# A bidirectional Mamba block with a mixture of experts: state copies to ScalarE, one table product to VectorE, and new step tables

## The chip, the core and the metric

The kernel runs on one core of a Trainium2 chip. Its engines each have an instruction stream of their own: TensorE (PE) multiplies and transposes, with weight loads (PEld) shown beside it, VectorE (DVE) runs the scans and most products, ScalarE (ACT) the exponentials and copies out of PSUM, GpSimd (POOL) products in SBUF and the indirect transfers, SyncE (SP) issues most transfers. They meet at semaphores only. The metric is the device time of one execution in microseconds.

## What is computed

`x` has 4 sequences of 1024 tokens with 256 features. It is normalized without scale or shift (`xn`), and the result is `x` plus two branches of `xn`:

```
# 1. Mamba, forward and on the flipped sequence (E = 512, N = 16), sum of both
xi, z = split(xn @ in_w)
xi    = silu(causal_conv4(xi) + conv_b)
dt, Bm, Cm = split(xi @ xproj_w)
delta = softplus(dt @ dt_w + dt_b);  A = -exp(A_log)
h = exp(delta_t * A) * h + (delta_t * xi_t) * B_t      # per channel and state
y_t = sum_n h * C_t
out = ((y + xi * Dp) * silu(z)) @ out_w
# 2. mixture of experts: layernorm, top 2 of 8, 1280 slots for an expert
gu = rows @ w12[e];  h = silu(gate) * up;  y = h @ w3[e]
out[token] += weight * y
```

## The kernel before

The scan is cut into 4 sequences (batches) x 4 units x 4 quarters `q`, 64 iterations numbered g = 0 to 63. A unit is one direction over one half of the sequence; units 0 and 1 are the forward halves, 2 and 3 the backward ones. Odd units go on from the end state of the unit before, held in the tile `state`. In an iteration the states of one quarter (4 of 16, for the 4 blocks of 128 channels) are scanned over 512 tokens: 16 steps, numbered s = 0 to 15.

At each step ScalarE makes the decay `ps_a` = exp(delta * A) (L1062), GpSimd has made the inputs `bm` for two steps at a time (L740), VectorE scans into `hy` (L1815), TensorE transposes four blocks of an earlier scan into `ps_hT` (L1439), and VectorE adds it, weighted by C, to the output (L1828). The transposes of step 12 thus begin with the scan of step 11's end, as those of step 0 begin with one some steps back.

Beside these steps each iteration carries three pieces of other work, one part at each step: the next unit's tile (the prologue part `pro`: `xi_in` L1223, convolution `conv_taps` L1242, `proj` L1252, `v` L1263, softplus on ScalarE L877 to L886, delta on VectorE L1710), the last unit's tile (the epilogue part `epi`: z L1291, turn L1311, output projection L1319, out L914), and two groups of 160 expert slots (gate and up L1349, down L1362, `slots` L1331, products on VectorE L1737 and GpSimd L660). Iterations 0 to 3 have no epilogue part, 60 to 63 no prologue part.

Where each part stands is written out by hand in four tables, `PE_AT`, `ACT_AT`, `DVE_AT` and `POOL_AT`. A number is the step at which the part is issued on that engine, relative to the iteration that it belongs to: a negative one is in the iteration before, 16 and above in the one behind. `due()` looks up which iteration a number means at a step. Each engine's `iteration()` first issues its own step (decay, transposes, scan, product) and then goes through the list of parts. No scheduler moves anything.

Two small copies stand on GpSimd: `save` (L698) keeps the last column of each state's scan in `state`, four an iteration, and `move_halo` (L634) keeps the last three columns of a tile for the next convolution.

In front of the loop stands a straight prologue: statistics and normalization of 32 token tiles, the router, the table of slots, and the first unit's four tiles, in an order written out for each engine (`stats`, `inverse_root`, `hits`, `make_table` on VectorE, `root`, `normed`, `turned`, `first_conv` and so on on ScalarE, `load_x`, `load_expert`, `store_turned`, `store_rows`, `store_b` on SyncE's queue). In `hits` (L1655) VectorE compares each group's expert row with the slots, in 16 turns, and forms one of two products (L1678); GpSimd forms the other, `weights` (L683), and TensorE adds both up in `add_rows_of` (L1198).

Of the kernel before, what the change touches and what calls it, by code (L numbers as in the profile page):

```python
# [78 lines left out]
PE_AT = dict(zlast=3, xi=-6, conv=(-1, 0), proj=3, v=6, c=5, y=17, z=8, turn=13, out=(15, 15), slots=1,  # L79
             gate=(7, 9, 12, 14), up=(7, 11, 14, 15), down=(18, 18, 20, 20), rows=22)  # L80
ACT_AT = dict(zlast=4, xi=-5, conv=(-3, 0), tanh=1, proj=5, c=6, abs=7, softplus=7, log=8, y=20, z=9, turn=13,
              out=16, slots=5, gate=(9, 10, 13, 15), half=(9, 10, 13, 15), down=22, rows=23, third=9, logset=3)
DVE_AT = dict(zlast=5, u2=2, delta=7, z=9, up=(8, 12, 14, 16))
POOL_AT = dict(halo=3, du=(5, 7), gated=6, hidden=(5, 7, 8, 9), gather=-6, accum=9, scatter=12)


def mixed_block(nc, x, ln_g, ln_b, routerT, w12T, w3T, mamba, const, out):

    ctx = ExitStack()
    with ctx:  # L90
# [1830 lines left out]
```

## Time and profile before

| | us |
|---|---|
| Runs | 2352.62, 2346.94, 2351.19 |
| Median of the runs | 2351.19 |
| Profiled execution | 2345.65 |
| Its span | 2343.9 |
| First scan in it | 136.26 |

Busy time of an engine counts instructions that compute; a wait on a semaphore isn't busy. The idle time in front of an instruction is put down to what released it. Windows that begin at the first scan of an iteration let one read a single stage: iterations 0 to 3 (136.26 to 268.00), 16 to 19 and 20 to 23 (677.31 to 813.42 and 813.42 to 950.70), 59 to 62 (2151.90 to 2285.60).

### The profile page before, as it was taken

What the parts mean: (1) busy time and instruction counts of PE and PEld (TensorE: products, weight loads), DVE (VectorE), ACT (ScalarE), POOL (GpSimd) and SP (SyncE); (2) the same over time, 40 slices, a digit from 0 to 9 for tenths busy, and PEclk for the clock granted to TensorE, in tenths of its full rate; (3) what the DMA queues carried; (4) which work ended last, traced back from release to release, by engine and by line L of the source; (5) the groups of instructions that cost most, each with busy time, mean ns of one, the idle gap of its engine ahead of it and who ended that gap; (6) DMA issues with size and microseconds to landing.
All of it is one profiled execution on the core that took longest, in us unless ns stands there. A gap on an engine that the chain in (4) does not pass through costs nothing.

```text
span 2343.9 us, 59357 instructions
## 1 busy us (share of the span) xinstructions
PE 2207.3 (94%) x16272; PEld 2029.2 (87%) x16272; DVE 2185.2 (93%) x2921; ACT 1641.6 (70%) x3169; POOL 2009.6 (86%) x1624
## 2 busy tenths in 40 slices
PE   6878999999999999999999999999999999999887
PEld 6768898889889988988988998898898889889776
DVE  7969999999999999999989999999999999999996
ACT  6567777777777777777767777777777777777553
POOL 0268899999999998999888999899989989999985
PEclk8889999999999999999999999999999999999999
DMA  7531222223222322323222232223223232211311
GB/s 225 191 105 51 73 71 66 55 53 104 52 67 70 86 51 51 91 52 80 70 66 55 52 105 55 67 70 84 49 52 91 55 80 71 63 42 36 91 41 20
DMA packets 115319, 170.48 MB, mean 73 GB/s; under 512 B 26994, under 2 KB 102770, under 8 KB 106804
## 3 DMA queue, kind: packets, MB, share of 16 engines
q1 hardware_dynamic: 87412, 138.07, 17.7%
q0 software_dynamic: 27648, 29.38, 9.0%
q8 instruction: 110, 1.80, 0.3%
q14 instruction: 149, 1.22, 0.2%
HBM read 137.63 MB, written 33.96 MB: 73 GB/s over the span
## 4 chain that ended last, share of the span: by engine, by line
PE 47%; DVE 17%; issue 15%; POOL 10%; ACT 4%; DVEq 1%; ACTq 1%; POOLq 0%; DMA 0%
PE ps_m L1349 12%; PE ps_hT L1439 11%; DVE hy L1815 10%; PE ps_m L1362 8%; POOL bm L740 6%; PE ps_x L1242 6%; DVE hy L1828 4%; PE ps_q L1319 4%; PE ps_q L1278 2%; PE ps_x L1252 2%; DVE tg L1737 1%; POOL out L716 1%; ACT ps_a L1062 1%; PE ps_q L1311 1%; ACT th L886 1%
## 5 line engine op out<-in xcount | busy, mean ns | idle before, releaser
L1828 DVE SCALAR_TENSOR_TENSOR hy<-ps_hT,c_t,hy 128x512 f32<-128x512 f32 x1024 | 749.4, 732 | 44.5 <-PE ps_hT L1439 43.4
L740 POOL TENSOR_TENSOR bm<-duT,big 128x1024 f32<-128x1024 f32 x256 | 665.2, 2600 | 12.9 <-DVE hy L1815 8.4
L740 POOL TENSOR_TENSOR bm<-big 128x1024 f32<-128x1024 f32 x256 | 662.5, 2588 | 6.7 <-DVE hy L1815 3.3
L1439 PE MATMUL ps_hT<-cst,hy 128*128 128x128 f32 x4096 | 627.8, 276 | 38.4 <-DVE hy L1815 35.6
L1349 PE MATMUL ps_m<-xbT,wmoe 128*128 128x160 f32 x4096 | 624.1, 300 | 10.4 <-ACT gs L935 5.7
L1815 DVE TENSOR_TENSOR_SCAN hy<-ps_a,state,bm 128x512 f32<-128x512 f32 x480 | 613.6, 1278 | 3.1 <-ACT ps_a L1062 1.3
L1815 DVE TENSOR_TENSOR_SCAN hy<-ps_a,bm 128x512 f32<-128x512 f32 x480 | 584.6, 1218 | 18.5 <-ACT ps_a L1062 11.6
L1349 PEld LDWEIGHTS ps_m<-xbT,wmoe 128*128 128x128 f32 x4096 | 573.2, 190 | 17.3 <-issue 12.8
L1439 PEld LDWEIGHTS ps_hT<-cst,hy 128*128 128x128 f32 x4096 | 477.3, 141 | 114.6 <-issue 79.2
L1062 ACT ACTIVATE ps_a<-big,negA 128x512 f32<-128x512 f32 x480 | 327.7, 691 | 96.3 <-DVE hy L1815 94.0
L1062 ACT ACTIVATE ps_a<-dT,negA 128x512 f32<-128x512 f32 x480 | 327.3, 691 | 59.9 <-DVE hy L1815 55.5
L1362 PE MATMUL ps_m<-hm,wmoe 128*128 128x160 f32 x2048 | 300.3, 299 | 1.9 <-POOL hm L660 1.9
L660 POOL TENSOR_TENSOR hm<-tg,gs 128x320 f32<-128x320 f32 x256 | 284.0, 1109 | 15.0 <-DVE tg L1737 6.7
L1362 PEld LDWEIGHTS ps_m<-hm,wmoe 128*128 128x128 f32 x2048 | 282.1, 190 | 2.7 <-POOL hm L660 2.6
L716 POOL DMA_INDIRECT out<-ybr,to_row x128 | 190.3, 1487 | 75.1 <-issue 67.7
L1242 PE MATMUL ps_x<-xi,taps 128*128 128x128 f32 x1488 | 189.0, 278 | 7.0 <-ACT ps_x L846 7.0
L1242 PEld LDWEIGHTS ps_x<-xi,taps 128*128 128x128 f32 x1488 | 179.8, 194 | 7.8 <-ACT ps_x L846 7.0
L929 ACT ACTIVATE tg<-ps_m 128x320 f32<-128x320 f32 x256 | 113.1, 442 | 102.0 <-PE ps_m L1349 100.8
L698 POOL COPY state<-hy 128x4 f32<-128x4 f32 (+1 forms) x256 | 107.6, 420 | 75.6 <-DVE hy L1815 75.6
L854 ACT ACTIVATE th<-ps_x 128x512 f32<-128x512 f32 x62 | 37.0, 597 | 180.8 <-PE ps_x L1242 180.7
L706 POOL DMA_INDIRECT xbr<-xf_d,from_row x128 | 124.0, 968 | 41.1 <-issue 34.5
L1291 PE MATMUL ps_q<-in_w,xnE 128*128 128x512 f32 x240 | 117.0, 610 | 29.5 <-issue 29.5
(193 smaller groups left out, 2982.8 us busy)
## 6 DMA issues: line engine op xcount, KB each, us to landing
big<-bT_d SPq DMA_DIRECT2D x64, 1024.0 KB, 4.9
wmoe<-in_w12T SPq DMA_DIRECT2D x64, 256.0 KB, 3.5
wmoe<-in_w3T SPq DMA_DIRECT2D x64, 128.0 KB, 3.4
xnP<-xnT_d SPq DMA_DIRECT2D x64, 128.0 KB, 4.5
xnE<-xnT_d SPq DMA_DIRECT2D x60, 128.0 KB, 2.1
out<-ygT POOLq DMA_DIRECT2D x60, 128.0 KB, 3.2
taps<-taps_d SPq DMA_DIRECT2D x8, 768.0 KB, 4.5
big<-in_x SPq DMA_DIRECT2D x8, 512.0 KB, 6.0
```

The source lines that it names most:

```text
L660: eng.tensor_tensor(hm[:, 2 * i:2 * i + 2, :].rearrange("p f c -> p (f c)"), tu[i % 2][:], gs[i % 2][:], ALU.mult).then_inc(hm_done, 1)
L706: eng.indirect_dma_start(xbr[:, j, :], None, xf_d, bass.IndirectOffsetOnAxis(ap=from_row[:, j, 0:1], axis=0)).then_inc(xb_in, 16)
L716: eng.indirect_dma_start(out, bass.IndirectOffsetOnAxis(ap=to_row[:, j, 0:1], axis=0), ybr[:, j * D:(j + 1) * D], None, bounds_check=TOKEN ...
L740: eng.tensor_tensor(bm[j % 2][:], duT[it.uu % 2][:, 2 * half:2 * half + 2, :], bbc[:, bass.ds(it.q % 2, 1), n, :].broadcast_to([P, 2, H]), ...
L1062: eng.activation((ps_x if third else ps_a[s % 2])[:, :], dT[it.uu % 2][:, e, :], ACT.Exp, scale=negA[DIR[it.uu]][:, bass.ds(it.q * NPI + n ...
L1242: ins = eng.matmul(x[:, e * P:(e + 1) * P], taps[:, e * HALO + k, :], xi[:, e, off:off + P], start=False, stop=(k == HALO - 1), skip_group ...
L1291: ins = eng.matmul(ps_q[:, :], xnE[:, k, :], in_w[d][:, k, E:2 * E], start=(k == 0), stop=(k == KD - 1))
L1349: ins = eng.matmul(ps_m[up][:, f * CH:(f + 1) * CH], w12[w][:, k, c0:c0 + P], xbT[:, k, :], start=(k == 0), stop=(k == KD - 1))
L1362: ins = eng.matmul(ps_m[0][:, k * CH:(k + 1) * CH], w3[w][:, f, k * P:(k + 1) * P], hm[:, f, :], start=(f == 0), stop=(f == FB - 1))
L1439: ins = eng.transpose(ps_hT[tt % 2][:, e * P:(e + 1) * P], h[n % 2][:, e, tt * P:(tt + 1) * P], ident)
L1815: eng.tensor_tensor_scan(h[n % 2][:, e, flip], ex_of(s)[:, flip], bm[s // 2 % 2][:, e % 2, flip], init, ALU.mult, ALU.add)\
L1828: eng.scalar_tensor_tensor(out=y[par][:, tt, :], in0=ps_hT[tt % 2][:, :], scalar=c_t[par][:, tt, bass.ds(it.q * NPI + n, 1)], in1=y[par][: ...
```

## The change

It has five parts. The state copies and the halo copy go from GpSimd to ScalarE, with steps of their own in `ACT_AT` (`save`, `halo`). In `hits` both products are on VectorE, GpSimd's `weights` is gone, and one semaphore, `s_addend`, stands for two. The second unit's first tile has its `xi` and both halves of its convolution bias, `next_xi` and `next_conv`, in the prologue, and the first iteration leaves them out (`begun`). The four step tables have other numbers. The prologue's order is another on SyncE, TensorE, ScalarE and VectorE. The computation is the same.

```
-PE_AT = dict(zlast=3, xi=-6, conv=(-1, 0), proj=3, v=6, c=5, y=17, z=8, turn=13, out=(15, 15), slots=1,
-             gate=(7, 9, 12, 14), up=(7, 11, 14, 15), down=(18, 18, 20, 20), rows=22)
-ACT_AT = dict(zlast=4, xi=-5, conv=(-3, 0), tanh=1, proj=5, c=6, abs=7, softplus=7, log=8, y=20, z=9, turn=13,
-              out=16, slots=5, gate=(9, 10, 13, 15), half=(9, 10, 13, 15), down=22, rows=23, third=9, logset=3)
-DVE_AT = dict(zlast=5, u2=2, delta=7, z=9, up=(8, 12, 14, 16))
-POOL_AT = dict(halo=3, du=(5, 7), gated=6, hidden=(5, 7, 8, 9), gather=-6, accum=9, scatter=12)
+PE_AT = dict(zlast=6, xi=-6, conv=(-1, 0), proj=3, v=6, c=4, y=17, z=9, turn=13, out=(14, 15), slots=0,
+             gate=(7, 10, 11, 12), up=(7, 11, 13, 14), down=(19, 19, 20, 20), rows=22)
+ACT_AT = dict(halo=1, save=(6, 10, 13, 17), zlast=7, xi=-5, conv=(-4, -1), tanh=1, proj=5, c=6, abs=7,
+              softplus=7, log=8, y=19, z=9, turn=14, out=15, slots=3, gate=(9, 11, 12, 15),
+              half=(9, 10, 12, 16), down=22, rows=23, third=8, logset=3)
+DVE_AT = dict(zlast=7, u2=1, delta=7, z=9, up=(8, 11, 13, 15))
+POOL_AT = dict(halo=3, du=(5, 6), gated=6, hidden=(5, 7, 7, 9), gather=-6, accum=9, scatter=12)
...
+                eng.activation(state[:, bass.ds(it.q * NPI + n, 1), :].rearrange("p a e -> p (a e)"),
+                               h[n % 2][:, :, col:col + 1].rearrange("p e a -> p (e a)"), ACT.Copy).then_inc(saved, 1)
...
+                eng.activation(dst, src, ACT.Copy).then_inc(halo, 1)
...
+                    eng.tensor_tensor(to_add[n % 2][:, :, 0:SR], hit[n % 2], per_token(token1[:, t0:t0 + TG], SR), ALU.mult)
+                    eng.tensor_tensor(to_add[n % 2][:, :, SR:2 * SR], hit[n % 2], per_token(wt[:, k, t0:t0 + TG], SR),
+                                      ALU.mult).then_inc(s_addend, 1)
...
             load_x(1)
             load_x(2)
             load_x(3)
+            load_w(0)
             load_router()
-            load_w(0)
+            load_expert(0)
             load_x(4)
+            load_x(5)
             store_turned(0)
-            load_x(5)
+            load_expert(1)
+            load_x(6)
+            load_expert(2)
+            load_x(7)
             store_turned(1)
...
-            load_expert(6)
+            store_rows(6)
+            store_rows(7)
             store_table()
-            store_rows(6)
-            load_expert(7)
-            store_rows(7)
             store_b(0, 3, 3)
...
             first_softplus(3)
-            first_c(2)
+            next_xi()
+            next_conv(0)
             first_c(3)
+            next_conv(1)
             make_negA(1)
             y_init(0, 3, 3, None)
...
+            first_u2(3)
             delta(0, 2, 2, sp0)
-            first_u2(3)
             make_table()
             du_first(2)
             keep_halo(3)
+            make_diag(1)
             delta(0, 3, 3, sp0)
```

The orders of instructions below are from the programs, not from a trace. A row is one or more like instructions in a row; two matmuls that add into one result count once.

TensorE before, from the turn of step 11 to that of step 15 and the first half of the next convolution (`ps_hT` transposed states, `ps_m` gate and up, `ps_q` the epilogue's turn and output projection, `ps_x` taps):

```order
L1439 MATMUL ps_hT<-cst,hy 128x128 x4
L1349 MATMUL ps_m<-xbT,wmoe 128x160 x4
L1439 MATMUL ps_hT<-cst,hy 128x128 x4
L1349 MATMUL ps_m<-xbT,wmoe 128x160 x4
L1439 MATMUL ps_hT<-cst,hy 128x128 x4
L1311 MATMUL ps_q<-cst,sz 128x128 x4
L1439 MATMUL ps_hT<-cst,hy 128x128 x4
L1349 MATMUL ps_m<-xbT,wmoe 128x160 x8
L1439 MATMUL ps_hT<-cst,hy 128x128 x4
L1319 MATMUL ps_q<-out_w,ygT 128x256 x4
L1349 MATMUL ps_m<-xbT,wmoe 128x160 x4
L1242 MATMUL ps_x<-xi,taps 128x128 x6
```

The same place on TensorE after the change:

```order
L1442 MATMUL ps_hT<-cst,hy 128x128 x4
L1351 MATMUL ps_m<-xbT,wmoe 128x160 x8
L1442 MATMUL ps_hT<-cst,hy 128x128 x4
L1351 MATMUL ps_m<-xbT,wmoe 128x160 x4
L1442 MATMUL ps_hT<-cst,hy 128x128 x4
L1313 MATMUL ps_q<-cst,sz 128x128 x4
L1351 MATMUL ps_m<-xbT,wmoe 128x160 x4
L1442 MATMUL ps_hT<-cst,hy 128x128 x4
L1321 MATMUL ps_q<-out_w,ygT 128x256 x2
L1351 MATMUL ps_m<-xbT,wmoe 128x160 x4
L1442 MATMUL ps_hT<-cst,hy 128x128 x4
L1321 MATMUL ps_q<-out_w,ygT 128x256 x2
```

Of the five groups of gate and up matmuls from step 11 on, one stood ahead of the turn of step 12 and four behind it; two stand ahead of it now and three behind. The output projection, whole at step 15 before, stands half in step 14 and half in step 15.

ScalarE before, from the decay of step 14 to the first of the next iteration (`ps_a` decays, `tg` and `gs` gate, `ps_x` convolution, `ygT` from L914 the output tile):

```order
L1062 ACTIVATE ps_a<-big,negA 128x512 x2
L929 ACTIVATE tg<-ps_m 128x320
L935 ACTIVATE gs<-ps_m 128x320
L1062 ACTIVATE ps_a<-big,negA 128x512
L846 ACTIVATE ps_x<-ps_x,cv_b,cv_w 128x128 x2
L914 ACTIVATE ygT<-ps_q 128x256
L1062 ACTIVATE ps_a<-big,negA 128x512
L854 ACTIVATE th<-ps_x 128x512
```

The same place on ScalarE after the change:

```order
L1054 ACTIVATE ps_a<-big,negA 128x512
L879 ACTIVATE ygT<-ps_q 128x512
L1054 ACTIVATE ps_a<-big,negA 128x512
L898 ACTIVATE tg<-ps_m 128x320
L815 ACTIVATE ps_x<-ps_x,cv_b,cv_w 128x128 x2
L883 ACTIVATE ygT<-ps_q 128x256
L1054 ACTIVATE ps_a<-big,negA 128x512
L904 ACTIVATE gs<-ps_m 128x320
L1054 ACTIVATE ps_a<-big,negA 128x512
L1036 ACTIVATE state<-hy 128x4
L1044 ACTIVATE xi<-xi 128x4x3
L823 ACTIVATE th<-ps_x 128x512
```

The output tile's copy stood behind decay 0 and stands ahead of it now; the state's last copy and the halo's stand behind decay 1.

ScalarE at the prologue's end, before, from the last tile's logarithm (`sz`) on:

```order
L886 ACTIVATE sz<-sz 128x512
L870 ACTIVATE c_t<-ps_x 128x16
L870 ACTIVATE c_t<-ps_a 128x16
L955 ACT_TABLE_LOAD
L955 ACTIVATE negA<-negA 128x64
L957 ACTIVATE negA<-negA 128x64
L893 ACTIVATE hy<-ps_q 128x512
L838 ACTIVATE xi<-ps_x 128x4x128
L846 ACTIVATE ps_x<-ps_x,cv_b,cv_w 128x128 x2
L1062 ACTIVATE ps_a<-dT,negA 128x512
L846 ACTIVATE ps_x<-ps_x,cv_b,cv_w 128x128 x2
L1062 ACTIVATE ps_a<-dT,negA 128x512
```

The same place after the change:

```order
L855 ACTIVATE sz<-sz 128x512
L807 ACTIVATE xi<-ps_x 128x4x128
L815 ACTIVATE ps_x<-ps_x,cv_b,cv_w 128x128 x2
L839 ACTIVATE c_t<-ps_a 128x16
L815 ACTIVATE ps_x<-ps_x,cv_b,cv_w 128x128 x2
L924 ACT_TABLE_LOAD
L924 ACTIVATE negA<-negA 128x64
L926 ACTIVATE negA<-negA 128x64
L862 ACTIVATE hy<-ps_q 128x512
L1054 ACTIVATE ps_a<-dT,negA 128x512 x2
```

The next unit's `xi` and both pairs of `ps_x` stood behind the constants and around the first decay; they stand ahead of the constants now, and the two decays follow one another.

## Rows read from the trace of the kernel before

**Rows 1.** The page, part 1: busy time, share of the span, instructions.

```profile
PE 2207.3 (94%) x16272; PEld 2029.2 (87%) x16272; DVE 2185.2 (93%) x2921; ACT 1641.6 (70%) x3169; POOL 2009.6 (86%) x1624
```

**Rows 2.** Windows: length, busy of PE, PEld, DVE, ACT, POOL; clock, DMA, GB/s.

```profile
136.26:268.00 131.74, 115.35 (x876) 108.44 (x877) 122.94 (x147) 92.73 (x179) 110.89 (x90) 0.97 0.24 71
677.31:813.42 136.11, 133.16 (x998) 122.74 (x997) 128.59 (x157) 99.48 (x193) 125.07 (x102) 1.00 0.27 71
813.42:950.70 137.28, 133.18 (x999) 122.77 (x999) 132.16 (x158) 99.42 (x193) 125.00 (x101) 1.00 0.25 65
2151.90:2285.60 133.70, 115.86 (x808) 101.85 (x807) 129.60 (x155) 75.97 (x144) 120.65 (x93) 1.00 0.24 60
```

**Rows 3.** Waits: who waits for whom, us in total, times, longest.

```profile
DVE hy L1828 <- PE ps_hT L1439: 43.4, 89, 1.6
...
PE ps_hT L1439 <- DVE hy L1815: 35.6, 65, 2.6
...
PE ps_q L1291 <- issue: 29.5, 56, 0.8
DVE big L1710 <- ACT th L886: 25.5, 31, 0.9
```

**Rows 4.** The chain of waits, 800 to 905: start, length, what.

```profile
804.87 0.65 PE ps_hT L1439 x4
805.53 1.09 PE ps_m L1349 x8
806.61 0.44 PE ps_hT L1439 x4
...
810.58 1.73 PE ps_q L1319 x8
```

**Rows 5.** Timelines of ScalarE, VectorE, TensorE: start, length, instruction, idle before, releaser.

```profile
812.43 0.38 ACT L914 ACTIVATE ygT<-ps_q 128x256 f32<-128x256 f32 x1 [0.22 <-PE ps_q L1319]
...
813.42 1.27 DVE L1815 TENSOR_TENSOR_SCAN hy<-ps_a,state,bm 128x512 f32<-128x512 f32 x1
...
826.54 1.15 PE L1263 MATMUL ps_q<-dtb,dt_w 17*128 17x128 f32 x8
...
830.54 0.69 DVE L1710 SCALAR_TENSOR_TENSOR dT<-ps_q,th 128x512 f32<-128x512 f32 x1 [0.67 <-ACT th L886]
...
837.64 1.28 DVE L1815 TENSOR_TENSOR_SCAN hy<-ps_a,state,bm 128x512 f32<-128x512 f32 x1
...
839.04 0.65 PE L1439 MATMUL ps_hT<-cst,hy 128*128 128x128 f32 x4 [0.49 <-DVE hy L1815]
```

**Rows 6.** Page and groups by shape: count, busy, mean ns, idle before, releaser.

```profile
L698 POOL COPY state<-hy 128x4 f32<-128x4 f32 (+1 forms) x256 | 107.6, 420 | 75.6 <-DVE hy L1815 75.6
...
L870 ACT ACTIVATE c_t<-ps_x 128x16 f32<-128x16 f32 x36 | 6.6, 184 | 6.3 <-PE ps_x L1269 5.9
...
L846 ACT ACTIVATE ps_x<-ps_x,cv_b,cv_w 128x128 f32<-128x128 f32 x248 | 95.8, 427 | 0.2
```

**Rows 7.** Timeline of ScalarE at the load of the logarithm's table.

```profile
818.52 1.28 ACT L1110 ACT_TABLE_LOAD   x1
819.82 0.69 ACT L1062 ACTIVATE ps_a<-big,negA 128x512 f32<-128x512 f32 x1
```

**Rows 8.** Timelines of the prologue: VectorE's products, SyncE's store, the first steps.

```profile
58.20 0.49 DVE L1678 TENSOR_TENSOR hm<-tg,wmoe 128x320 f32<-128x320 f32 x1
...
99.28 1.04 DVE L1678 TENSOR_TENSOR hm<-tg,wmoe 128x320 f32<-128x320 f32 x1
...
123.94 0.43 SPq L464 DMA_DIRECT2D bT_d<-dtb  x1
...
128.01 0.69 DVE L1710 SCALAR_TENSOR_TENSOR dT<-ps_q,sz 128x512 f32<-128x512 f32 x1 [6.50 <-ACT sz L886]
...
133.04 4.64 POOL L740 TENSOR_TENSOR bm<-duT,big 128x1024 f32<-128x1024 f32 x2 [1.32 <-DMA big<-bT_d]
...
142.81 1.22 DVE L1815 TENSOR_TENSOR_SCAN hy<-ps_a,bm 128x512 f32<-128x512 f32 x1 [4.01 <-ACT ps_a L1062]
```

More of the change, by code:

```diff
@@ L336, in due, with begun @@
             return (before, now, after)[1 - step // STEPS] if step % STEPS == s else None
+        def begun(it):
+            return isinstance(it.g, int) and it.g == 0
         def first_g(b, uu):
@@ L627, in zero_halo @@
                 eng.memset(xi[:, :, 0:HALO] if d == 0 else xi[:, :, P:P + HALO], 0.0).then_inc(halo0, 1)
-            def move_halo(d, ps):
-                held(tap, ps + 1)
-                tail, head = xi[:, :, P:P + HALO], xi[:, :, 0:HALO]
-                src, dst = (tail, head) if d == 0 else (head, tail)
-                eng.tensor_copy(dst, src).then_inc(halo, 1)
             def make_du(uu, q, ps, i):
@@ L749, in iteration @@
                         product(now, j)
-                    if j == 0 and before:
-                        save(before, NPI - 1)
-                    if j in (3, 5, 7) and now:
-                        save(now, (j - 3) // 2)
                     near = [2 * j, before, now, after]
@@ L1071, in iteration @@
                     near = [s, before, now, after]
+                    for n, step in enumerate(ACT_AT["save"]):
+                        it = due(step, *near)
+                        if it:
+                            save(it, n)
                     it = due(ACT_AT["slots"], *near)
@@ L1091, in iteration @@
                         y_init((it.uu + 1) % UNITS, it.q, it.g + TT, it.g - TT if it.epi else None)
+                    it = due(ACT_AT["halo"], *near)
+                    if it and it.pro:
+                        move_halo(DIR[(it.uu + 1) % UNITS], it.g + TT)
                     it = due(ACT_AT["xi"], *near)
-                    if it and it.pro:
+                    if it and it.pro and not begun(it):
                         xi_out(DIR[(it.uu + 1) % UNITS], it.g + TT)
@@ L1096, in iteration @@
                         it = due(step, *near)
-                        if it and it.pro:
+                        if it and it.pro and not begun(it):
                             conv_now(DIR[(it.uu + 1) % UNITS], it.g + TT, i)
@@ L1491, in iteration @@
                     it = due(PE_AT["xi"], *near)
-                    if it and it.pro:
-                        first = isinstance(it.g, int) and it.g == 0
-                        xi_in(DIR[(it.uu + 1) % UNITS], it.g + TT,
-                              None if first else it.g * 16 + (ACT_AT["third"] + 1 + SCAN0 - 16))
+                    if it and it.pro and not begun(it):
+                        xi_in(DIR[(it.uu + 1) % UNITS], it.g + TT, it.g * 16 + (ACT_AT["third"] + 1 + SCAN0 - 16))
                     for i, step in enumerate(PE_AT["conv"]):
@@ L1756, in _ @@
             stats(0, 1)
-            fold_router()
             inverse_root(0, 1, 1)
@@ L1775, in _ @@
             first_u2(1)
+            delta(0, 0, 0, sp0)
             keep_halo(1)
-            delta(0, 0, 0, sp0)
             inverse_root(1, 2, 5)
@@ L1780, in _ @@
             du_first(0)
+            keep_halo(2)
             place(1)
```

199 lines of the change are left out of this document (93 added, 106 removed).

## The prediction

> **What bounds the kernel now.** I read the page's busy shares first, then busy times by stretch, then the list of waits, then the chain of waits through one steady iteration, and last each engine's order of time. The page has TensorE at 94%, VectorE at 93%, GpSimd at 86% and ScalarE at 70% of the span of 2343.9 us [rows 1]. So two engines stand near full, and the question is which one sets the period. By stretch, each of the two middle rows being four iterations: a unit of even number takes 136.11/4 = 34.03 us an iteration, one of odd number 137.28/4 = 34.32, mean 34.17. TensorE works 133.17/4 = 33.29 of it, VectorE 32.15 or 33.04 [rows 2]. The granted clock is 1.00 there, so no clock is to be won. The first four iterations, which have no epilogue part, take 131.74/4 = 32.94 each, and the last four, without a prologue part, 33.4; VectorE is the fullest there, in the last four with GpSimd next to it [rows 2].
>
> Neither engine is full, so a loop through both sets the period. The waits name its links: VectorE waits at the addition for TensorE's transposes (43.4 us in all), VectorE's delta waits for ScalarE's logarithm (25.5 in one of the two kinds of unit), TensorE waits for scans (35.6), and its z product stands 29.5 us behind delta, by "issue" [rows 3]. One closed turn: TensorE starts turning states of scan 12 at 804.87, works without a gap through gates, output, taps and projection, and ends `v` at 827.69: 22.82 us [rows 4, 5]. ScalarE then runs absolute value, exponential, a decay, logarithm until delta starts at 830.54: 2.85. VectorE goes from delta to the end of scan 11 at 838.92: 8.38. At 839.04 TensorE turns again: 0.12. Sum 34.17, the mean period [rows 5].
>
> **The change, part by part.** *TensorE's steps.* Whatever stands between the turn of scan 12 and `v` lengthens the loop; whatever stands between `v` and that turn is free while TensorE waits there. The new order moves one gate group of eight matmuls, 1.09 us [rows 4], to ahead of the turn of scan 12. One up group goes from step 15 to 14, within the stretch; it may wait some 0.2 for VectorE's product, since the buffers come free one step earlier, and two other moves shift about 0.1 (both my estimates, from 0.44 us a turn [rows 4]). The stretch becomes 22.82 - 1.09 + 0.30 = 22.03, the loop 22.03 + 2.85 + 8.38 + 0.12 = 33.38. TensorE's own work, unchanged, is 33.29 [rows 2], so the loop nearly meets it: 34.17 - 33.38 = 0.79 an iteration. With the loop's slack gone altogether it is 34.17 - 33.30 = 0.87; if two engines so nearly equal still trade waits, as 33.7 for a period would mean, 0.47. z moved to step 9 stands behind a turn whose scan is past delta, and the wait of 29.5/56 = 0.53 [rows 3] fills with work; it is part of the same loop and isn't counted twice. The same holds for VectorE's wait at the addition of step 0 (43.4 over 89 waits), which loses the output projection ahead of it: half of that now stands in step 14.
>
> *Copies on ScalarE.* GpSimd loses four state copies an iteration, 0.42 each, and their wait for scans, 75.6/256 = 0.30: 4 x 0.72 = 2.9 us [rows 6], and the short halo copy, which I don't count. In the steady part GpSimd isn't on the loop, so that is worth nothing there. In the first and last four TensorE has less to do and GpSimd's 110.89 and 120.65 weigh more [rows 2]; one copy with its wait stands between its products: 8 x 0.72 = 6. ScalarE has no copy of 128x4; its smallest comparable row, 128x16, takes 0.184 [rows 6]; GpSimd's 0.42 is the other bound. I take 0.18, since a ScalarE row is nearer than another engine's. Five of them, halo with them, add 0.9 us to the 24.9 of 34 that ScalarE works [rows 2]. Queued behind each on ScalarE is the next decay, for which VectorE's scan waits; the copies are due when their scan is one or two steps past, the halo just before the tanh that already waits for the same taps, so I cost them nothing. If that cover is gone, each costs its 0.18: 0.72 an iteration at most.
>
> *Prologue.* Third scan now comes 14.8 us after delta of the fourth tile (128.01 to 142.81) [rows 8]: ScalarE first does tail, taps and constants, and the next unit's xi and taps stand behind the first decays. In the new order xi and taps come straight behind the last logarithm, ahead of everything else: xi 0.69 at most, four tap passes of 0.43, a c copy of 0.18, the load 1.28 with two short passes of about 0.2, y 0.69 at most, decay 0.69, where xi, y and the two short ones go by the nearest rows, decay and c copy [rows 6, 7]: 5.7. So scan 0 can start some 5.9 after delta's start and the third one two scans of 1.22 [rows 8] on, 8.4. Next late is GpSimd: its pair of products ends 133.04 + 4.64 = 137.68, 9.7 after delta [rows 8], and would end at 8.7 if SyncE, with the expert loads out of its way, issued the store of 123.94 a us sooner (an estimate). Then the third scan comes 8.8 after delta: 14.8 - 8.8 = 6 us. *Hits.* A turn on VectorE is 0.49 alone and 1.04 while GpSimd forms the other product [rows 8]; so two on VectorE alone cost 0.98 against 1.04, and the shorter turn gives a little, sixteen times 0.1 = 1.6. With a diagonal and other steps moved behind, the front gains about 3. Against it: SyncE now issues loads of experts ahead of the turned rows' stores, which feed the first tiles. No row prices that; I bound it between nothing and a store's landing late by as much as GpSimd's load did here, 4 us from delta's end to the product at 133.04, and take 1. -6 - 3 + 1 = -8; ends are +4, where 6 and 3 are lost to the store and the load, and -13, where 1 isn't lost, the pair comes 2 sooner and the front gains 5. Waits are moved: VectorE's wait on GpSimd's product goes, and TensorE's adding waits for VectorE alone.
>
> Sum against the profiled execution: iterations 4 to 59, 56 x 0.79 = 44; the eight at the ends 6; prologue 8: 58. 2345.65 - 58 = 2287.7. The median of the runs is 5.5 above that execution, and from it 2351.19 - 58 = 2293. I take **2290**. Bounds: 49 + 13 + 6 = 68 gives 2278, and some 12 more if the modelled ends of matmuls hide 0.2 an iteration; 26 + 6 - 4 = 28 gives 2323.
>
> **Rivals.** *Waits form again* (0.16). With VectorE at 32.6 and TensorE at 33.3 of 34.17, each order of steps has left about 0.9 of waiting; if the new one leaves 0.62 of it, the gain is 0.25 x 56 + 14 = 28, from the median near 2322. For it: both engines trade many short waits [rows 3]. Against: a whole group leaves the loop.
>
> *ScalarE blocks at the turn of the iteration, slower* (0.11). The copy of the output tile, 0.38, now stands ahead of decay 0, 0.69, where it stood behind (due 16, now 15). In the trace, 8.55 us lie between the turn of scan 12 (804.87) and scan 0 (813.42) [rows 4, 5]. TensorE's new list up to the last output matmul is 0.65 + 3 x 1.09 + 4 x 0.44 + 1.73 = 7.41 long; with 0.38 + 0.69 that is 8.48. There is no margin: each us that TensorE comes late is a us that scan 0, and all scans behind it, come late. VectorE's waits, 25.5/31 = 0.82 at delta and 43.4/89 = 0.49 at the additions [rows 3], absorb the first 0.8 or so; beyond some 0.95 late the kernel is slower than before. At 1.4 late: 56 x (1.4 - 0.82) = 32, less 15 from ends and prologue, 2351 + 17, about 2363 to 2368. For it: TensorE waits for scans, up to 2.6 at once [rows 3]. Against: such waits are in the old 8.55 too.
>
> *A table load with its drain* (0.05). At ScalarE's step 3 the copies of the slots (due 5, now 3) and y (20, now 19) now stand ahead of the table load, which leaves some 0.3 before scan 4 (my estimate from the passes' lengths). In the trace a load takes 1.28 and the next decay starts 0.02 after it, at 819.82 [rows 7]. The Trainium skill, "ScalarE: Activation LUTs", What ACT_TABLE_LOAD costs, puts a drain of about 1380 ns beside the 1283 of the load. The load agrees with it; a drain behind it does not show. As a mechanism of this kernel: a second stall as long as the load, 1.28 [rows 7], less the 0.3, makes scan 4 late by 1.0, which takes the 0.79 away and leaves the ends' gain at best: about 2349, no change.
>
> *VectorE, not TensorE, is the floor* (0.04). Weight loads fill 122.77 of 137.28 us, 89%, less than VectorE's 132.16 [rows 2]. If matmuls can close up, the floor is VectorE's mean 32.6: 56 x 1.57 = 88 and 15 more, near 2243. Against: eight gate matmuls back to back take 1.09 in the chain [rows 4], so much that the sum of such pieces fills the period. The Trainium skill, "Perfetto Trace Analysis", Identifying the Most-Contended Engine, says that matmul busy time is no measure for TensorE and weight-load share is a better one; by it, this would be the answer; the chain's rows don't agree with it so far.
>
> *Copies dear on ScalarE* (0.05): at 0.42 with cover gone for one in two, 0.3 an iteration: near 2307.
>
> **Chances.** The forecast has 0.59, by its own bounds 2270 to 2323; with the rivals faster than before, 0.16, 0.05 and 0.04, faster is 0.84; same is 0.05, slower 0.11. A difference of 0.3%, 7 us, is about what a measurement of this kernel can tell from none. The range 2266 to 2332 leaves out 0.04 below and 0.16 above.
>
> **What would show it.** Right: period of the middle iterations 33.4 in both kinds of unit; VectorE's wait at the addition of step 0 all but gone, the one at delta 0.4 to 0.6; no z wait by "issue"; five ScalarE copies an iteration of about 0.2; GpSimd below 84%; first scan near 130, third near 133. Wrong: scan 0 waiting for ScalarE's decay behind the output copy (the second rival), a period over 33.9, a first scan later than 136, copies over 0.3, or a wait behind the table load.

## The result, and the profile after

| | before, us | after, us |
|---|---|---|
| Runs | 2346.94 to 2352.62 (4) | 2316.34 to 2319.56 (4) |
| Median | 2349.35 | 2317.82 |
| Span of the profiled execution | 2343.9 | 2314.7 |

The ratio is 0.9855, 95% interval 0.984 to 0.9871: faster, by 31.5 us or 1.5%. The time lies in the range, and in the forecast's own bounds, near their upper end; the gain is about half of the 59 that was forecast.

The starts of scan 0 in the two profiled executions say where the 29.2 us between their spans went:

| Stretch | before, us | after, us | difference |
|---|---|---|---|
| start to iteration 1 | 169.27 | 165.59 | -3.7 |
| iterations 1 to 3 | 98.73 | 100.67 | +1.9 |
| iterations 4 to 59 (56) | 1917.55 | 1889.58 | -28.0 |
| iterations 60 to 62 | 100.02 | 101.78 | +1.8 |
| rest | 58.33 | 57.08 | -1.2 |

So the steady part fell from 34.24 to 33.74 us an iteration, 0.50 where 0.79 was forecast, and the iterations at the two ends became longer. The page's busy shares after, to read against [rows 1], and the first line of its chain:

```profile
PE 2215.4 (96%) x16272; PEld 2020.0 (87%) x16272; DVE 2185.4 (94%) x2937; ACT 1686.2 (73%) x3486; POOL 1951.7 (84%) x1292
...
PE 84%; DVE 7%; issue 4%; ACT 2%; POOL 2%; DMA 0%; DVEq 0%; ACTq 0%; POOLq 0%; SPq 0%
```

The chain that ended last is 84% TensorE; before, TensorE had 47% of it, VectorE 17%, "issue" 15%. The windows that answer to [rows 2] (length, then busy time of PE, PEld, DVE, ACT, POOL, clock, DMA share, GB/s):

```profile
133.40:266.30 132.90, 116.11 (x875) 109.44 (x873) 123.47 (x149) 94.89 (x197) 108.87 (x71) 0.96 0.23 69
...
669.26:803.02 133.76, 133.19 (x997) 121.95 (x995) 128.65 (x156) 102.37 (x214) 122.09 (x82) 1.00 0.27 71
803.02:939.27 136.25, 134.23 (x998) 122.00 (x997) 132.13 (x156) 102.32 (x214) 122.20 (x81) 1.00 0.26 66
...
2122.80:2257.60 134.80, 120.80 (x799) 104.40 (x798) 129.45 (x154) 78.28 (x161) 118.18 (x76) 0.96 0.23 60
```

Even units: 133.76/4 = 33.44 us, TensorE idle for 0.14 of it, so by the trace they stand at TensorE's own work. Odd units: 34.06, TensorE idle 0.5. At the end the granted clock is 0.96 where it was 1.00. The waits after, to read against [rows 3]:

```profile
ACT ygT L883 <- PE ps_q L1321: 124.6, 60, 2.8
DVE hy L1830 <- PE ps_hT L1442: 24.6, 63, 1.4
PE ps_hT L1442 <- DVE hy L1830: 23.1, 35, 2.0
DVE big L1712 <- ACT th L855: 15.8, 31, 0.8
DVE hy L1817 <- ACT ps_a L1054: 14.4, 26, 3.5
...
PE ps_q L1293 <- issue: 3.1, 14, 0.3
```

The z wait of 29.5 us is all but gone (3.1), VectorE's wait at the additions is down from 43.4 to 24.6, the one at delta from 25.5 to 15.8. Three waits have grown: ScalarE's for the output projection is 124.6 us where it was 11.7, TensorE's for an addition 23.1 where it was 2.7, and scans wait for ScalarE's decays 26 times. Before it was 10 times, 12.9 us in all, but of those only 1.4 us lay in the steady part (275 to 2130 us), where it is 9.3 now. The waits in the even unit's window (669.26 to 803.02) have one for each of its four iterations:

```profile
DVE hy L1817 <- ACT ps_a L1054: 1.4, 4, 0.6
```

These waits belong to one place, the turn of the iteration, here the one at 836.87 (timelines of TensorE, ScalarE, VectorE):

```profile
834.22 1.03 PE L1321 MATMUL ps_q<-out_w,ygT 128*128 128x256 f32 x4
...
835.38 0.38 ACT L883 ACTIVATE ygT<-ps_q 128x256 f32<-128x256 f32 x1 [2.10 <-PE ps_q L1321]
835.74 0.69 ACT L1054 ACTIVATE ps_a<-big,negA 128x512 f32<-128x512 f32 x1
...
836.87 1.28 DVE L1817 TENSOR_TENSOR_SCAN hy<-ps_a,state,bm 128x512 f32<-128x512 f32 x1 [0.32 <-issue]
```

TensorE's output projection ends at 835.25, ScalarE has waited 2.10 us for it, copies the tile, and only then makes decay 0, so VectorE's scan 0 comes 0.32 late. That is the place of the prediction's second rival. Of the 52 scans 0 of iterations 8 to 59, one started after more than 0.1 us of idle time in the trace before; in the trace after it is 42, with a median of 0.31 us.

One correction to the words ahead of the orders of instructions: a row there counts instructions, and it is the trace that shows each of these matmuls as two records, the transposes as one (eight records for the four matmuls of a gate group). Nothing in the sums hangs on it.

### The profile page after: what moved, and what is told of

It is laid out like the page before. It is cut to its first block, busy times and chain, and to the rows that moved or that the text cites. A ratio compares the mean times of both kernels' runs of the same rounds, so it can differ in the third digit from the quotient of the medians.

```text
span 2314.7 us, 59406 instructions
## 1 busy us (share of the span) xinstructions
PE 2215.4 (96%) x16272; PEld 2020.0 (87%) x16272; DVE 2185.4 (94%) x2937; ACT 1686.2 (73%) x3486; POOL 1951.7 (84%) x1292
## 4 chain that ended last, share of the span: by engine, by line
PE 84%; DVE 7%; issue 4%; ACT 2%; POOL 2%; DMA 0%; DVEq 0%; ACTq 0%; POOLq 0%; SPq 0%
PE ps_m L1351 22%; PE ps_hT L1442 18%; PE ps_m L1364 12%; PE ps_x L1244 7%; PE ps_q L1293 4%; PE ps_x L1225 4%; PE ps_q L1321 4%; PE ps_q L1265 3%; PE ps_x L1254 3%; DVE hy L1830 2%; DVE hy L1817 2%; PE ps_q L1280 2%; PE ps_m L1376 1%; PE ps_q L1313 1%; POOL bm L715 1%
## 5 line engine op out<-in xcount | busy, mean ns | idle before, releaser
L1830 DVE SCALAR_TENSOR_TENSOR hy<-ps_hT,c_t,hy 128x512 f32<-128x512 f32 x1024 | 747.3, 730 | 24.9 <-PE ps_hT L1442 24.6
L715 POOL TENSOR_TENSOR bm<-big 128x1024 f32<-128x1024 f32 x256 | 651.8, 2553 | 29.8 <-DVE hy L1817 28.3
L715 POOL TENSOR_TENSOR bm<-duT,big 128x1024 f32<-128x1024 f32 x256 | 652.8, 2557 | 24.3 <-DVE hy L1817 16.8
L1442 PE MATMUL ps_hT<-cst,hy 128*128 128x128 f32 x4096 | 608.3, 277 | 29.6 <-DVE hy L1830 23.1
L1351 PEld LDWEIGHTS ps_m<-xbT,wmoe 128*128 128x128 f32 x4096 | 570.5, 191 | 34.6 <-issue 31.5
L1442 PEld LDWEIGHTS ps_hT<-cst,hy 128*128 128x128 f32 x4096 | 469.0, 141 | 108.8 <-DVE hy L1830 73.9
L657 POOL TENSOR_TENSOR hm<-tg,gs 128x320 f32<-128x320 f32 x256 | 300.8, 1178 | 66.7 <-DVE tg L1739 66.7
L1739 DVE SCALAR_TENSOR_TENSOR tg<-tg,ps_m 128x320 f32<-128x320 f32 x256 | 123.3, 482 | 4.1 <-PE ps_m L1351 3.6
L904 ACT ACTIVATE gs<-ps_m 128x320 f32<-128x320 f32 x256 | 110.2, 431 | 22.1 <-PE ps_m L1351 20.4
L1321 PE MATMUL ps_q<-out_w,ygT 128*128 128x256 f32 x480 | 123.5, 380 | 0.0
```

The costliest lines, as they stand in the source:

```text
L657: eng.tensor_tensor(hm[:, 2 * i:2 * i + 2, :].rearrange("p f c -> p (f c)"), tu[i % 2][:], gs[i % 2][:], ALU.mult).then_inc(hm_done, 1)
L715: eng.tensor_tensor(bm[j % 2][:], duT[it.uu % 2][:, 2 * half:2 * half + 2, :], bbc[:, bass.ds(it.q % 2, 1), n, :].broadcast_to([P, 2, H]), ...
L1321: ins = eng.matmul(ps_q[:, 0:D], ygT[:, e * P:(e + 1) * P], out_w[d][:, e, :], start=(e == 0), stop=(e == ET - 1))
L1351: ins = eng.matmul(ps_m[up][:, f * CH:(f + 1) * CH], w12[w][:, k, c0:c0 + P], xbT[:, k, :], start=(k == 0), stop=(k == KD - 1))
L1442: ins = eng.transpose(ps_hT[tt % 2][:, e * P:(e + 1) * P], h[n % 2][:, e, tt * P:(tt + 1) * P], ident)
L1830: eng.scalar_tensor_tensor(out=y[par][:, tt, :], in0=ps_hT[tt % 2][:, :], scalar=c_t[par][:, tt, bass.ds(it.q * NPI + n, 1)], in1=y[par][: ...
```

## The experiments

All ratios are to the kernel before on the same chip, with 95% intervals. The experiments were run on three chips, so those of different chips are compared by their ratios and periods. Periods are means over iterations 4 to 59 of the profiled execution: 34.24 before, 33.74 after.

**1. The steps alone.** The kernel before with the four tables of the change, without the entries for the copies.

```
-PE_AT = dict(zlast=3, ... z=8, ... out=(15, 15), slots=1, gate=(7, 9, 12, 14), up=(7, 11, 14, 15), ...)
+PE_AT = dict(zlast=6, ... z=9, ... out=(14, 15), slots=0, gate=(7, 10, 11, 12), up=(7, 11, 13, 14), ...)
...
```

> The kernel before with the new step tables alone: copies stay on GpSimd, the prologue is the old one, both hits' products where they were. Theory (the steps carry the steady gain, the copies nothing there): iterations 4 to 59 come down from 34.24 to about 33.75 us each, -28 us, the ends give 0 to +2, so 2349 - 27 = 2322, ratio near 0.9885. Rival (GpSimd without the copies is what lets the steps close up): period 34.0 or more, ratio 0.994 to 1.000, and GpSimd's products are late, with VectorE's scans waiting for them.

Measured: 2322.07, ratio 0.9874 (0.9857 to 0.989), period 33.74, the changed kernel's to the second decimal. The steps carry the whole steady gain. Its first iteration took 36.0 us (136.99 to 173.01) against 33.0 before, but at a granted clock of 0.82 against 0.90, with TensorE busy for 29.66 against 26.26; whether the new steps had a part in it is not shown.

**2. The copies alone.** The kernel before with `save` and `move_halo` on ScalarE.

```
-                eng.tensor_copy(dst, src).then_inc(halo, 1)
+                eng.activation(dst, src, ACT.Copy).then_inc(halo, 1)
...
+ACT_AT = dict(halo=1, save=(6, 10, 13, 17), zlast=4, ...
```

> The kernel before with the state copies and the halo copy on ScalarE alone, at the steps of the changed kernel; all other steps and the prologue old. Theory (GpSimd is not on the loop, and ScalarE hides five copies of 0.2): ratio within 0.002 of 1, the period stays at 34.2, GpSimd's busy time falls by some 100 us. Rival (GpSimd matters): period 33.9 or less, ratio 0.99. Second rival (copies are in the decays' way): slower, ratio 1.005 or more, with scans waiting for ScalarE.

Measured: 2351.18, ratio 0.9995 (0.9985 to 1.0004), period 34.32. Worth nothing.

**3. The prologue alone.** The changed kernel with the old tables and the copies on GpSimd.

```
-PE_AT = dict(zlast=6, xi=-6, conv=(-1, 0), ...
+PE_AT = dict(zlast=3, xi=-6, conv=(-1, 0), ...
...
+                    if j in (3, 5, 7) and now:
+                        save(now, (j - 3) // 2)
```

> The changed kernel with the old step tables and the copies back on GpSimd: only the prologue's order, the hits on VectorE and the second unit's first tile in the prologue are new. Theory (the changed prologue starts the scans 3 us sooner and the first iteration's end comes 3.7 sooner, nothing else moves): ratio 0.998 to 0.9985, 2349 - 4 = 2345. Rival (the 2.6 us lost in the first iteration and more of the 8 expected come from the new steps meeting the prologue): -6 to -8, ratio 0.9970.

Measured: 2345.29, ratio 0.9969 (0.9955 to 0.9983). By the median that is the rival's -6; by the trace iteration 1 starts at 165.12, 4.15 earlier than before, which is near the theory's 3.7. The theory's other half isn't there: the first scan starts at 135.93, 0.33 earlier and not 3. The interval, 4 to 11 us, holds both ends, so the size stays open within it.

**4. The copies back.** The changed kernel with the copies on GpSimd.

```
-                    for n, step in enumerate(ACT_AT["save"]):
...
+                    if j == 0 and before:
+                        save(before, NPI - 1)
```

> The changed kernel with the state copies and the halo copy back on GpSimd; new steps and new prologue. Theory (copies are worth nothing in the steady part): the same as the changed kernel within 4 us, 2316 to 2322, ratio to the kernel before 0.9855 to 0.988. Rival (GpSimd's relief is part of the gain, 0.2 us an iteration or more): 2330 or more, with GpSimd's products and hidden products late and TensorE waiting at down and up.

Measured: 2314.42, ratio 0.9842 (0.9828 to 0.9857), period 33.76. In the steady part the copies' engine doesn't matter with the new steps either; at the loop's start it does, see experiment 12.

**5. The output copy back behind decay 0.** The changed kernel with one number changed.

```
-              softplus=7, log=8, y=19, z=9, turn=14, out=15, slots=3, gate=(9, 11, 12, 15),
+              softplus=7, log=8, y=19, z=9, turn=14, out=16, slots=3, gate=(9, 11, 12, 15),
```

> The changed kernel with ScalarE's copy of the output tile back at step 16, behind decay 0. Theory (the second rival at small size: in the changed kernel scan 0 waits 0.3 us an iteration for decay 0, which stands behind that copy, which waits 2 us for TensorE's output projection; VectorE comes late from it and TensorE waits for the addition of step 1): odd units 34.05 to about 33.7, even units, at TensorE's own 33.3 of work, to 33.4; 28 x 0.3 = 8 to 10 us less than the changed kernel, near 2309. Rival (TensorE is the floor in both kinds of unit, and a copy that ends later holds up TensorE's y product, which waits for the same PSUM tile): 2316 to 2325.

Measured: 2302.39, ratio 0.978 (0.9757 to 0.9804), period 33.49. Windows of the same even and odd units:

```profile
669.31:802.31 133.00, 132.70 (x998) 122.00 (x996) 128.66 (x158) 102.30 (x212) 122.08 (x82) 1.00 0.27 72
802.31:936.85 134.54, 133.64 (x1000) 122.12 (x999) 132.05 (x157) 102.43 (x214) 122.19 (x81) 1.00 0.25 67
```

Odd units come to 33.64, even ones to 33.25, with TensorE busy 132.70 of 133.00. At the turn of the iteration (ScalarE, then VectorE):

```profile
834.80 0.38 ACT L883 ACTIVATE ygT<-ps_q 128x256 f32<-128x256 f32 x1 [0.43 <-PE ps_q L1321]
835.14 0.69 ACT L1054 ACTIVATE ps_a<-big,negA 128x512 f32<-128x512 f32 x1
...
835.89 1.27 DVE L1817 TENSOR_TENSOR_SCAN hy<-ps_a,state,bm 128x512 f32<-128x512 f32 x1
```

The scan no longer waits, and ScalarE's wait for the projection is 0.43. Over the run, scans wait 4.8 us for decays where it was 14.4, and of the 52 scans 0 one starts after more than 0.1 us of idle time. The theory holds, and the gain is larger than it said: even units gain too. TensorE's busy time in the even unit fell with them, from 133.19 to 132.70 us for the same work, so the busy time that the trace gives is no fixed floor. This version beats both kernels.

**6. The gate and up groups alone.** The kernel before with the new steps of these groups only.

```
-             gate=(7, 9, 12, 14), up=(7, 11, 14, 15), down=(18, 18, 20, 20), rows=22)
+             gate=(7, 10, 11, 12), up=(7, 11, 13, 14), down=(18, 18, 20, 20), rows=22)
...
-              ... gate=(9, 10, 13, 15), half=(9, 10, 13, 15), ...
+              ... gate=(9, 11, 12, 15), half=(9, 10, 12, 16), ...
-DVE_AT = dict(zlast=5, u2=2, delta=7, z=9, up=(8, 12, 14, 16))
+DVE_AT = dict(zlast=5, u2=2, delta=7, z=9, up=(8, 11, 13, 15))
-... hidden=(5, 7, 8, 9), ...
+... hidden=(5, 7, 7, 9), ...
```

> The kernel before with only the gate and up groups' steps changed, on the four engines (gate and up on TensorE, tanh and half on ScalarE, the products on VectorE and GpSimd). Theory (the group moved ahead of the turn of step 12 is nearly the whole gain of the steps): period 34.24 to 33.8, ratio 0.988 to 0.990, near 2325. Rival (the output projection, z and the rest of the steps carry half of it): period 34.0, ratio 0.994, near 2337. As the prediction's loop had it alone: 34.24 - 0.79 = 33.45, near 2305.

Measured: 2375.67, ratio 1.0095 (1.0072 to 1.0117), period 34.71: slower than before, and all three expectations fall. Its waits:

```profile
PE ps_m L1349 <- DVE tg L1737: 55.9, 64, 1.2
...
DVE hy L1815 <- POOL state L698: 20.0, 42, 3.5
```

In each iteration TensorE waits 55.9/64 = 0.87 us ahead of an up group, at step 14, for VectorE's product, which was 4.5 us in four waits before; and scan 0 waits for GpSimd's last state copy. In the changed kernel the first half of the output projection, 0.87 us, stands ahead of that up group, and the wait is 4.8 us in all: the halved projection would cover it. The sizes fit; a run with the split alone was not made, so this is argued and not shown.

**7. z back at step 8**, on the kernel of experiment 5.

```
-PE_AT = dict(zlast=6, xi=-6, conv=(-1, 0), proj=3, v=6, c=4, y=17, z=9, turn=13, out=(14, 15), slots=0,
+PE_AT = dict(zlast=6, xi=-6, conv=(-1, 0), proj=3, v=6, c=4, y=17, z=8, turn=13, out=(14, 15), slots=0,
```

> The changed kernel with ScalarE's output copy at step 16 (2302 us, period 33.49), and TensorE's z product back from step 9 to step 8. Theory (z's wait of 0.53 an iteration, by issue behind delta, is what the steps won besides the gate group): TensorE waits 0.5 there again, period 33.8 to 34.0, 2320 to 2330. Rival (the prediction's loop: z lies between v and the turn of step 12, where TensorE's time was free, so its place is worth nothing): period 33.5 to 33.6, under 2309.

Measured: 2321.76, ratio 0.9866 (0.9845 to 0.9888), period 33.85 against 33.49. The wait of before is back to the tenth:

```profile
PE ps_q L1293 <- issue: 29.5, 56, 0.8
```

So 0.53 of waiting an iteration is worth 0.36 of the period.

**8. The gate and up groups back**, on the kernel of experiment 5.

```
-             gate=(7, 10, 11, 12), up=(7, 11, 13, 14), down=(19, 19, 20, 20), rows=22)
+             gate=(7, 9, 12, 14), up=(7, 11, 14, 15), down=(19, 19, 20, 20), rows=22)
-              ... gate=(9, 11, 12, 15), half=(9, 10, 12, 16), ...
+              ... gate=(9, 10, 13, 15), half=(9, 10, 13, 15), ...
-DVE_AT = dict(zlast=7, u2=1, delta=7, z=9, up=(8, 11, 13, 15))
+DVE_AT = dict(zlast=7, u2=1, delta=7, z=9, up=(8, 12, 14, 16))
-... hidden=(5, 7, 7, 9), ...
+... hidden=(5, 7, 8, 9), ...
```

> The changed kernel with ScalarE's output copy at step 16 (2302 us, period 33.49), and the gate and up groups back at their old steps on all four engines. Theory (with z at step 9 and the turn's copy at step 14 the group's place counts: the stretch from the turn of step 12 to v grows by 1.09, of which 0.4 to 0.8 ends in the period): 33.9 to 34.3, 2326 to 2348. Rival (the groups' steps are worth nothing by themselves, as the run with them alone on the kernel before had it, 23 us slower than before): 33.4 to 33.6, 2298 to 2309.

Measured: 2495.73, ratio 1.061 (1.0588 to 1.0631), period 36.88, far outside both. TensorE's waits:

```profile
PE ps_m L1333 <- DVE tg L1739: 89.3, 63, 2.0
PE ps_hT L1442 <- DVE hy L1817: 54.4, 64, 2.3
PE ps_q L1321 <- ACT ygT L879: 47.7, 60, 1.0
```

The slots' turn, now due at step 0, waits for VectorE's last product, which the old steps put at step 16, the same step; the output projection meets ScalarE's turn copy before that is done. The run says that the steps fit only together; it doesn't price the group.

**9. More work on TensorE**, in the changed kernel: the first gate group done twice, at step 7.

```
+                if i == 0 and not up:
+                    for f in range(2):
+                        c0 = (2 * i + f) * P
+                        for k in range(KD):
+                            eng.matmul(ps_m[up][:, f * CH:(f + 1) * CH], w12[w][:, k, c0:c0 + P],
+                                       xbT[:, k, :], start=(k == 0), stop=(k == KD - 1))
```

> The changed kernel with one gate group (1.09 us of TensorE's time) done twice an iteration at step 7, between v and the turn of step 12, where work was free in the loop of the kernel before. Theory (TensorE's whole work is now the floor in even units): even units 33.5 to 34.5, +1.0; odd units, with 0.6 of TensorE's time idle, +0.6 to +1.0; in all 50 to 65 us more than the changed kernel, near 2372. Rival (the loop through both engines still sets the period, and TensorE waits in that place): less than 0.4 an iteration, under 2345.

Measured: 2358.59, ratio 1.0021 (1.0007 to 1.0034), period 34.41. **10. More work on VectorE**, in the changed kernel:

```
+        junk = sb("junk", [P, ET])
...
+                eng.tensor_reduce(junk[:], ps_q[:, :].rearrange("p (e t) -> p e t", e=ET), AX_X, ALU.add)
                 eng.scalar_tensor_tensor(out=dT[uu % 2][:, :, bass.ds(tt * P, P)],
```

> The changed kernel with a reduction of one 128x512 tile, about 0.6 us, added on VectorE just ahead of delta; its result isn't used. Theory (TensorE is the floor in even units, VectorE's line of waits at the iteration's turn sets odd ones): even units +0.2 or less, odd units +0.5; some 20 us more than the changed kernel, near 2338. Rival (the loop v, softplus, delta, scan 11 still sets the period in all units): +0.6 everywhere, 35 to 38 us, near 2355. Second rival (TensorE is the floor everywhere): under 8 us, near 2322.

Measured: 2350.94, ratio 0.999 (0.9977 to 1.0004), period 34.28. The windows of even and odd units, of 9 first:

```profile
677.11:814.06 136.95, 136.60 (x1029) 126.46 (x1027) 128.64 (x156) 102.19 (x214) 122.02 (x82) 1.00 0.26 69
814.06:952.50 138.44, 137.20 (x1030) 126.60 (x1029) 132.56 (x157) 102.55 (x214) 122.19 (x81) 1.00 0.24 65
```

and of 10, with the row of the added instruction:

```profile
679.76:815.53 135.77, 133.16 (x997) 121.94 (x996) 130.89 (x160) 102.18 (x214) 122.06 (x82) 1.00 0.26 71
815.53:953.62 138.09, 134.12 (x998) 121.97 (x997) 134.31 (x160) 102.44 (x214) 122.21 (x81) 1.00 0.25 64
...
L1713 DVE TENSOR_REDUCE junk<-ps_q 128x4 f32<-128x512 f32 x64 | 44.2, 691 | 27.7 <-ACT th L856 22.6 <-ACT sz L856 4.9
```

1.09 us on TensorE (0.85 and 0.74 by its busy time) cost (136.95 - 133.76)/4 = 0.80 in even and 0.55 in odd units; 0.69 on VectorE cost 0.50 and 0.46. By the ratios 9 is some 39 us above the changed kernel: the theory's 50 to 65 was too high, and its rival falls. 10 is some 32 us above it: the theory's 0.2 in even units is wrong, and the size is nearer to the first rival's 35 than to the theory's 20. Work ahead of delta still shows for two thirds or more of its length, in both kinds of unit. Read together: in even units TensorE's work and the loop through delta both lie within 0.3 us of the period, in odd units within 0.2 to 0.5, and work added to either shows.

**11. Both.** The kernel of experiment 5 with the copies on GpSimd, the edits of 4 and 5 together.

```
-ACT_AT = dict(halo=1, save=(6, 10, 13, 17), zlast=7, ... out=15, slots=3, ...
+ACT_AT = dict(zlast=7, ... out=16, slots=3, ...
...
+                        save(before, NPI - 1)
```

> The changed kernel with ScalarE's output copy at step 16 and the state and halo copies back on GpSimd. Theory (the copies' engine counts for nothing, as in the two runs before): 2298 to 2306, as with the copies on ScalarE. Rival (with the turn of the iteration free, GpSimd is the next to be late, by its 2.9 us of copies and waits): 2310 or more, scans waiting for GpSimd's products or copies.

Measured: 2300.16, ratio 0.9772 (0.9753 to 0.979), period 33.50. As 5.

**12. TensorE's idle time at the start filled.** The kernel of experiment 5 with, in iterations without z:

```
+                    elif it and it.pro:
+                        eng.wait_ge(d_done, it.g + (TT + 1))
+                        for e in range(2 * ET):
+                            eng.transpose(ps_q[:, e % ET * P:(e % ET + 1) * P], ident, ident)
```

> The changed kernel with ScalarE's output copy at step 16, and in iterations 0 to 3, which have no z product, eight transposes of a constant on TensorE in its place, where it otherwise stands idle for 2 us. Theory (in iteration 2 that idle time is followed by a stretch at the lower granted clock, 0.95 over the iteration, and costs 1.9 us): clock 1.00 and 32.9 us in iteration 2 instead of 34.87, 2 us less in all, 2300. Rival (the drop comes from elsewhere): iteration 2 stays at 34.8, and the transposes cost up to 0.9 an iteration.

Measured: 2300.44, ratio 0.978 (0.9762 to 0.9799), too close to 5 to tell by the time. Iteration 2, of 5 and of 12, each with the turn of step 10 on TensorE:

```profile
200.78:235.65 34.87, 31.23 (x233) 29.61 (x233) 31.56 (x40) 23.99 (x50) 28.26 (x19) 0.95 0.13 30
...
219.45 0.66 PE L1442 MATMUL ps_hT<-cst,hy 128*128 128x128 f32 x4 [2.03 <-DVE hy L1830]
```

```profile
198.44:231.65 33.21, 30.66 (x241) 28.81 (x241) 31.45 (x40) 23.99 (x50) 28.26 (x19) 1.00 0.14 32
...
217.10 0.66 PE L1442 MATMUL ps_hT<-cst,hy 128*128 128x128 f32 x4 [0.68 <-DVE hy L1834]
```

The idle 2.03 us is 0.68, the granted clock 1.00 and the iteration 1.7 us shorter, as the theory had it. It is one profiled execution of each, but the other traces agree. Experiment 9, which also adds work on TensorE there, is idle 0.93 us and has 1.00 and 33.20 us. The changed kernel, 7, 8 and 10 are idle 2.01 to 2.62 us and have 0.95 and 34.85 to 35.89. The versions with the new tables and the copies on GpSimd (1, 4 and 11) are idle 1.72 or 1.73 and have 1.00 and 32.91. So with the new tables the copies on ScalarE do cost something, though not in the steady part: 1.9 us in iteration 2, of which 0.3 is the longer idle time and the rest went with the clock.

## Why the prediction was half right

**The sign and the bound were right.** TensorE's 33.3 us was named as the floor and 33.38 as the loop. The even unit of the windows came to 33.44; with the one number of experiment 5 the mean over all iterations is 33.49. The loop's stretch from the turn of step 12 to v was put at 22.03; in the chain of the trace after it runs from 827.72 to 850.05, 22.33:

```profile
827.72 0.44 PE ps_hT L1442 x4
...
848.97 1.08 PE ps_q L1265 x8
```

The rival with VectorE as the floor fell: its 32.6 was not reached, no steady unit in any trace is below 33.2. Of the prediction's signs, the z wait, delta's wait (15.8/31 = 0.51) and the copies' 0.20 came as said; GpSimd stands at 84%, not below; the first and third scans came at 133.42 and 136.52, not near 130 and 133; and one sign of being wrong came, scan 0 waiting for the decay behind the output copy.

**The steady term, 44 forecast, 28 measured.** The step that failed is the turn of the iteration. The prediction counted TensorE's list there as 7.41 us, with copy and decay 8.48 of 8.55, wrote "there is no margin", and then put this in a rival with 0.11, all or nothing, and zero into the forecast. Its sum also has lengths alone and nothing for the hand-overs. In the turn shown above the list runs from 827.72 to 835.25, 7.53 us; 0.13 us pass until the copy starts, 0.44 between the decay's end (836.43) and the scan, and scan 0 comes 9.15 us after the turn of step 12. The lateness was there in most iterations and cost 0.25 us each by experiment 5, 56 x 0.25 = 14 of the 16 missing. The rival's estimate that VectorE's waits would absorb the first 0.8 was wrong as well: 0.3 us of lateness already cost 0.25. TensorE's longer wait for additions, of which 8.1 us lie in the steady part where there were none, is one way in which it came back to TensorE; it covers some 0.14 an iteration, and the rest isn't traced. The prediction's own low case for this term, 0.47 at a period of 33.7, is nearly what came, but without this place as its reason. A margin of 0.07 us called for a term in the sum and not only for a rare case.

**The cause of the steady gain was named too narrowly.** "One gate group moved" was made the whole term. By experiment 6 the gate and up groups' new steps alone cost 23 us, with an up group waiting 0.87 where the prediction allowed 0.2; what took the wait away in the changed kernel is, most likely, the halved projection at the same step. What the group's move is worth among the other new steps stays open (experiment 8). And z, which the prediction called "part of the same loop" and didn't count, is worth 0.36 by experiment 7: TensorE stood 0.53 behind delta with other work queued, and two thirds of that is lost where TensorE is nearly full. That 0.79 lies near what experiment 5 reaches, 34.24 - 33.49 = 0.75, is because it was the whole distance to the floor, not because its parts were right; so far it is luck.

**Copies: the cover held, the gain didn't come.** ScalarE's row:

```profile
L1036 ACT ACTIVATE state<-hy 128x4 f32<-128x4 f32 x144 | 29.1, 202 | 0.0
```

0.20 each where 0.18 was taken, and the steady period the same within 0.08 us with them on either engine (experiments 2, 4 and 11). GpSimd's relief at both ends, 6 us, was not there: experiments 2 and 4 find nothing, iterations 1 and 3 take 32.91 us before and after, VectorE is the fullest there [rows 2], and the trace before has no wait for GpSimd's copies.

**Prologue, 8 forecast, 3.7 by this pair of traces.** The step with its sizes was right, from delta on (VectorE after; compare [rows 8]):

```profile
128.44 0.69 DVE L1712 SCALAR_TENSOR_TENSOR dT<-ps_q,sz 128x512 f32<-128x512 f32 x1 [5.33 <-ACT sz L855]
...
133.42 2.34 DVE L1817 TENSOR_TENSOR_SCAN hy<-ps_a,bm 128x512 f32<-128x512 f32 x2 [3.51 <-ACT ps_a L1054]
...
136.52 2.33 DVE L1817 TENSOR_TENSOR_SCAN hy<-ps_a,bm 128x512 f32<-128x512 f32 x2
```

The third scan comes 8.1 us after delta, 8.8 was forecast, 14.8 before. Over the traces of all versions it is 7.8 to 9.6 with the new prologue and 14.7 to 15.2 with the old one. Wrong was the front: delta starts at 128.44 against 128.01, not 2 sooner. It waits 5.33 us for ScalarE's logarithm there, so the hits' shorter turns (2.00 us where it was 2.15; 0.1 less was forecast) did not reach it. Of the 6.3 won at the third scan 2.6 went back by the end of iteration 0. How much in all stays open: iteration 1 starts between 165.1 and 168.7 in the traces with the new prologue, between 169.3 and 173.9 in those with the old one, and experiment 3's interval of 4 to 11 holds the 8.

**The two ends** gave +1.9 and +1.8 instead of -6. In front it is iteration 2 alone, 34.85 us at a granted clock of 0.95. At the end iteration 60 is 0.7 shorter, 61 is 2.15 longer at 0.90 and 62 is 0.3 longer at 0.95.

**Rivals not met.** The table load is followed at once by the next decay, as before (ScalarE after):

```profile
842.16 1.28 ACT L1109 ACT_TABLE_LOAD   x1
843.46 0.69 ACT L1054 ACTIVATE ps_a<-big,negA 128x512 f32<-128x512 f32 x1
```

No drain shows. Of the rival in which waits form again, the time is near its 2322, but the waits stand at one place with a name, and experiment 5 removes them.

## What to carry to other kernels

Where the sum says that a step moved ahead of another leaves a margin of almost nothing, put the lateness, and the hand-overs between the engines, into the forecast itself; here a small steady loss came, not none and not all. In a schedule by tables, price a move by what stands around it after all moves together: the same groups' moves were part of a gain of 28 us and, alone, a loss of 23. And a wait on an engine that is about to become the floor is worth much of its length, here 0.36 of 0.53, though the loop that was drawn gave it nothing.

## What the runs showed of the hardware

TensorE's granted clock fell near idle stretches in the loop's ends. In the changed kernel's iteration 61 TensorE stood idle 1.33 and 1.02 us, and the 16 records of the next down group then took 4.48 us, where such a group takes 2.3. The last line is the window of that iteration, with its clock:

```profile
2190.70 0.81 PE L1442 MATMUL ps_hT<-cst,hy 128*128 128x128 f32 x4 [1.33 <-DVE hy L1830]
2192.54 1.12 PE L1442 MATMUL ps_hT<-cst,hy 128*128 128x128 f32 x4 [1.02 <-DVE hy L1830]
2193.45 4.48 PE L1364 MATMUL ps_m<-hm,wmoe 128*128 128x160 f32 x16
...
2188.72:2224.07 35.35, 30.94 (x194) 26.68 (x192) 32.53 (x38) 18.14 (x38) 29.43 (x19) 0.90 0.21 52
```

That is about half speed, the lower of its two levels, 1.2 GHz for 2.4. The kernel before had 1.00 in these iterations and took 33.20 us for the same one, with TensorE busy for 27.80 where it is 30.94 now. Filling the idle time in iteration 2 kept the clock at 1.00 (experiments 9 and 12). But not every such gap is followed by the lower level: the kernel before stood idle 2.26 us in iteration 60 and 1.95 in iteration 61 at 1.00, and experiment 10 2.32 us in iterations 1 and 3. What decides, no run shows.
